# A GRU scan step: VectorE makes the rest of zh, z comes ahead of 1-z, TensorE's side work follows the candidate's products

### What is the reference?

```python
def step(h, inp):
    xz_t, xr_t, xc_t = inp
    z = jax.nn.sigmoid(xz_t + h @ Wwz.T + bwz)
    r = jax.nn.sigmoid(xr_t + h @ Wwr.T + bwr)
    c = jnp.tanh(xc_t + h * r @ Ww.T + bw)
    h_new = z * h + (1.0 - z) * c
    return (h_new, h_new)
h0 = jnp.zeros((b_, h_dim), x.dtype)
_, hs = jax.lax.scan(step, h0, (xz, xr, xc))
out = jax.nn.sigmoid(jnp.einsum('tbh,dh->btd', hs, Wo) + bo)
```

### What does the change do?

In a scan step GpSimd no longer computes zh_b; VectorE does, after omz and ahead of the two u_a, and waits there for GpSimd's zh. ScalarE computes z ahead of 1-z, and VectorE zh_a ahead of omz. TensorE runs both side slots of a step, each followed by its bias, after the candidate's products; before, the even slot ran beside the products with h_a, and its bias between those with rh_a.

```diff
--- before.py
+++ after.py
@@ -381,9 +381,6 @@
                     nc.gpsimd.tensor_tensor(rh[:, 0], r[:, 0], old[:, 0], ALU.mult).then_inc(g["rh"][0], 1)
                     pool.wait_ge(g["z"], now)
                     nc.gpsimd.tensor_tensor(zh[:], z[:], old, ALU.mult).then_inc(g["zh"], 1)
-                    pool.wait_ge(g["zh"], now)
-                    pool.wait_ge(g["zh_a"], now)
-                    nc.gpsimd.tensor_tensor(zh_b[:], zh[:], zh_a[:], ALU.subtract).then_inc(g["zh_b"], 1)
                     if s % GS == 1 and not (first and q == 0):
                         output(group(q), load, q)
 
@@ -445,9 +442,9 @@
                         act.wait_ge(g["r_pre"][m], now)
                         nc.scalar.activation(r[:, m], pre_r[q][m][:, k:k + B], ACT.Sigmoid).then_inc(g["r"][m], 1)
                     act.wait_ge(g["z_pre"], now)
+                    nc.scalar.activation(z[:], pre_z[q][:, :, k:k + B], ACT.Sigmoid).then_inc(g["z"], 1)
                     nc.scalar.activation(one_less_z[:], pre_z[q][:, :, k:k + B], ACT.Sigmoid, scale=-1.0).then_inc(
                         g["one_less_z"], 1)
-                    nc.scalar.activation(z[:], pre_z[q][:, :, k:k + B], ACT.Sigmoid).then_inc(g["z"], 1)
                     for m in range(KC):
                         act.wait_ge(g["c_pre"][m], now)
                         nc.scalar.activation(c[:, m], pre_c[q][m][:, k:k + B], ACT.Tanh).then_inc(g["c"][m], 1)
@@ -635,10 +632,13 @@
                             dve.wait_ge(g["rh_a"][0], now)
                         v.tensor_tensor(rh_b[:, m], rh[:, m], rh_a[:, m], ALU.subtract).then_inc(g["rh_b"][m], 1)
 
+                    dve.wait_ge(g["z"], now)
+                    v.tensor_tensor(zh_a[:], z[:], old, ALU.mult).then_inc(g["zh_a"], 1)
                     dve.wait_ge(g["one_less_z"], now)
                     v.tensor_tensor(omz[:], one_less_z[:], h_unit[:], ALU.mult).then_inc(g["omz"], 1)
-                    dve.wait_ge(g["z"], now)
-                    v.tensor_tensor(zh_a[:], z[:], old, ALU.mult).then_inc(g["zh_a"], 1)
+                    dve.wait_ge(g["zh"], now)
+                    dve.wait_ge(g["zh_a"], now)
+                    v.tensor_tensor(zh_b[:], zh[:], zh_a[:], ALU.subtract).then_inc(g["zh_b"], 1)
 
                     for m in range(KC):
                         dve.wait_ge(g["c"][m], now)
@@ -650,7 +650,6 @@
                         dve.wait_ge(g["u"][m], now)
                         v.tensor_tensor(u_b[:, m], u[:, m], u_a[:, m], ALU.subtract).then_inc(g["u_b"][m], 1)
 
-                    dve.wait_ge(g["zh"], now)
                     v.tensor_tensor(h_a[:], u[:], zh[:], ALU.add).then_inc(g["h_a"], 1)
                     v.tensor_tensor(new, u[:], zh[:], ALU.add).then_inc(g["h"], 1)
                     dve.wait_ge(g["h"], nxt)
@@ -841,22 +840,19 @@
 
                     recur_chunks(R, r_now, u_a, u_b, g["u_a"], g["u_b"], now, g["r_pre"], rest_of_zh, 1,
                                  ((0, 0), (1, 0), (0, 1), (1, 1)))
-                    if k > 0:
-                        side(2 * k)
                     pe.wait_ge(g["h_a"], now)
                     whole_state(Z, z_now, h_a)
-                    if k == 0:
-                        side(2 * k)
                     pe.wait_ge(g["h_b"], now)
                     last = whole_state(Z, z_now, h_b)
                     last.then_inc(g["z_pre"], 1)
                     pe.wait_ge(g["r"][KC - 1], now)
-                    recur_chunks(C, c_now, rh_a, rh_b, g["rh_a"], g["rh_b"], now, g["c_pre"], lambda: side_bias(2 * k), 0,
+                    recur_chunks(C, c_now, rh_a, rh_b, g["rh_a"], g["rh_b"], now, g["c_pre"], lambda: None, 0,
                                  ((0, 0), (0, 1), (1, 0), (1, 1)))
 
                     r_next = [pre_r[(s + 1) % BODY // GS][m][:, (s + 1) % GS * B:(s + 1) % GS * B + B] for m in range(KC)]
-                    side(2 * k + 1)
-                    side_bias(2 * k + 1)
+                    for slot in (2 * k, 2 * k + 1):
+                        side(slot)
+                        side_bias(slot)
                     pe.wait_ge(g["zh_a"], now)
                     for m in range(KC):
                         pe.wait_ge(g["c"][m], now)
```

### What did one profiled run look like?

How to read it: one execution, slowest core, us unless ns; L and a number is a source line. 1 busy time by engine, 2 the same in 40 slices (tenths; PEclk the granted TensorE clock), 3 DMA queues, 4 the chain that set the end, 5 groups by cost and what they waited for, 6 DMA issues and landing times.

```text
span 2031.4 us, 102253 instructions
## 1 busy us (share of the span) xinstructions
PE 1856.9 (91%) x38986; PEld 1663.6 (82%) x38986; DVE 1637.8 (81%) x9579; ACT 738.8 (36%) x3618; POOL 870.8 (43%) x2278
## 2 busy tenths in 40 slices
PE   4999999998898999999999999899999999999988
PEld 3787888886797888888888888788888888888888
DVE  5877777776797888888888888878888888888887
ACT  1545454545233333333333333333333333333333
POOL 5666666661243333333333333333333333333333
PEclk8999999999999999999999999999999999999999
DMA  2111111110000000000000000000000000000000
GB/s 59 33 40 34 39 34 40 32 41 18 16 17 14 14 14 17 14 14 17 14 14 16 15 14 17 14 14 14 15 16 14 16 15 14 16 15 14 16 15 14
DMA packets 56238, 41.55 MB, mean 20 GB/s; under 512 B 3732, under 2 KB 53426, under 8 KB 55864
## 3 DMA queue, kind: packets, MB, share of 16 engines
q1 hardware_dynamic: 51768, 27.11, 4.6%
q0 software_dynamic: 4096, 8.46, 2.0%
HBM read 18.78 MB, written 16.78 MB: 18 GB/s over the span
## 4 chain that ended last, share of the span: by engine, by line
PE 61%; issue 9%; DVE 6%; ACT 1%; POOL 1%; DMA 0%; POOLq 0%; DVEq 0%
PE bank L744 61%; DVE u_b L651 3%; DVE u L648 2%; DVE u_a L647 2%; ACT c L453 1%; POOL rstd L349 0%; DMA emb<-table,ids_now 0%; POOL emb L311 0%; DVE xf L583 0%; PE bank L669 0%; ACT scan_x L406 0%; POOLq L55 0%; POOLq L179 0%; POOL scales L369 0%; POOL gwork L334 0%
## 5 line engine op out<-in xcount | busy, mean ns | idle before, releaser
L446 ACT ACTIVATE r<-bank 128x32 f32<-128x32 f32 x1024 | 153.0, 198 | 690.3 <-PE bank L744 690.3
L744 PE MATMUL bank<-scan_x,w_x 128*128 (+1 forms) x1548 | 372.9, 324 | 1.1 <-ACT scan_x L406 1.1
L381 POOL TENSOR_TENSOR rh<-r,h 128x32 f32<-128x32 f32 x512 | 134.4, 262 | 536.1 <-ACT r L446 536.1
L383 POOL TENSOR_TENSOR zh<-z,h 128x64 f32<-128x64 f32 x512 | 195.8, 383 | 369.4 <-ACT z L450 369.4
L744 PE MATMUL bank<-u_a,w_h 128*128 128x32 f16 x4096 | 211.4, 179 | 112.0 <-issue 111.7
L629 DVE TENSOR_TENSOR rh_a<-r,h 128x32 f16<-128x32 f32 x1024 | 181.5, 219 | 127.6 <-ACT r L446 120.8
L744 PEld LDWEIGHTS bank<-u_a,w_h 128*128 128x128 f16 x4096 | 167.2, 97 | 117.5 <-issue 114.6
L744 PEld LDWEIGHTS bank<-scan_x,w_x 128*128 128x128 f32 x1548 | 239.3, 195 | 1.8 <-ACT scan_x L406 1.5
L648 DVE TENSOR_TENSOR u<-c,omz 128x32 f32<-128x32 f32 x1024 | 240.0, 234 | 0.1
L744 PE MATMUL bank<-u_b,w_h 128*128 128x32 f16 x4096 | 207.9, 179 | 10.9
L448 ACT ACTIVATE one_less_z<-bank 128x64 f32<-128x64 f32 x512 | 115.0, 225 | 278.5 <-PE bank L744 278.5
(11 more groups left out here) (112 smaller groups left out, 4427.3 us busy)
## 6 DMA issues: line engine op xcount, KB each, us to landing
residual_scratch<-h SPq DMA_DIRECT2D x32, 256.0 KB, 2.4
res<-residual_scratch SPq DMA_DIRECT2D x128, 64.0 KB
out<-fin SPq DMA_DIRECT2D x128, 64.0 KB
emb<-table,ids_now POOLq DMA_INDIRECT x128, 2.8
w_h_in<-whT SPq DMA_DIRECT2D x1, 768.0 KB, 5.5
w_x<-wxT SPq DMA_DIRECT2D x1, 384.0 KB, 3.9
w_expert_in<-expert_wT SPq DMA_DIRECT2D x1, 320.0 KB, 3.0
const<-consts SPq DMA_DIRECT2D x1, 131.5 KB, 2.5
```

Source lines behind the costliest of these rows:

```text
L381: nc.gpsimd.tensor_tensor(rh[:, 0], r[:, 0], old[:, 0], ALU.mult).then_inc(g["rh"][0], 1)
L383: nc.gpsimd.tensor_tensor(zh[:], z[:], old, ALU.mult).then_inc(g["zh"], 1)
L446: nc.scalar.activation(r[:, m], pre_r[q][m][:, k:k + B], ACT.Sigmoid).then_inc(g["r"][m], 1)
L744: return mm(dst, w, x, start=first, stop=last, skip_group_check=True)
```

### How long did it take before?

| | |
|---|---|
| time, median of 3 runs | 2031.42 us (2030.15 to 2033.73) |
| the profiled execution's own time: its span | 2031.4 us |
| TensorE (PE) busy | 1856.9 us, 91% |
| VectorE (DVE) busy | 1637.8 us, 81% |
| GpSimd (POOL) busy | 870.8 us, 43% |
| ScalarE (ACT) busy | 738.8 us, 36% |
| mean granted TensorE clock | 0.950 |
| VectorE's u and u_a, for each half | 234 and 195 ns, 1024 times each |
| GpSimd's zh and zh_b | 383 and 340 ns, 512 times each |

### Faster or slower?

Run time went up by 1.2%.

The kernel after takes 2057.29 us (median of 4 runs, 2056.12 to 2058.69), the kernel before 2032.58 us (2030.15 to 2034.06) beside it. The ratio is 1.0119, with a 95% interval from 1.0104 to 1.0133: 24.7 us slower. The forecast was 2076 us, slower, in a range from 2048 to 2098.

A forecast was written before the change was run, and what follows sets the result against it. It took the chain from r to rh_b, then TensorE's work behind it, to bound the step: 1.06 + 0.72 + 0.42 + 0.52 = 2.72 us, mean 2.70. The 0.09 more times 512 is 46 us: 2076 us, 8 in 10 within 2048 to 2098.

The forecast's parts named there:

- everything behind the moved product must still run before the next r: In the scan step: a second side product moves behind rh_b, and TensorE must run all behind it before the next r.
- the start of rh_b stays where it is: In the scan step: r, rh and rh_b set when rh_b starts, not TensorE; r to rh_b's end 1.06 us, before 1.09.
- The rival: In the scan: without the side product ahead, rh_b ends about 0.13 us earlier; step 2.59, kernel 2022 us; chance of faster 0.17.
- ahead of h_b TensorE will idle: In the scan step: TensorE waits ahead of h_b, since VectorE starts h_b only as r starts (1202.51 and 1202.52).
- zh_b comes earlier and a wait of TensorE goes: Ahead of TensorE's zh_b products: about 0.22 us of waiting, partly for GpSimd's zh_b, is removed.
- zh_b on VectorE delays u_a by about 0.1, which costs nothing much: On VectorE in the scan step: u_a comes about 0.1 us later, but TensorE only comes to it later still.
- a mean step of 2.70 us, 0.09 more than 2.61, times 512 steps, is 46 us: Over the whole scan: the mean step grows by 0.09 us to 2.70, which times 512 is 46 us.
- the base: The scan before the change: 512 steps of about 2.61 us, from two steps of 2.62 and 2.60.
- the new ordinary step: The scan step with two sides and biases: 1.06 plus 0.72 plus 0.42 plus 0.52 us, 2.72 in all.
- the first step of a group: The scan step with one bias: forecast at 2.66 us.

### Why was the prediction right in its direction and too large in its size?

**The main cause.** The change moved a second side product of TensorE, 0.35 us with its bias (two take 0.69), from a place where it filled a wait to a place where everything waits behind it. The forecast rested on just this: everything behind the moved product must still run before the next r. The move alone, with nothing else of the change, makes the kernel 30 us slower (2058.12 us, ratio 1.0149), somewhat more than the whole change (24.7 us, 1.0119). Leaving out six bias products of 0.06 us for each four steps saves 0.09 us per sixteen steps in the kernel before and 0.68 in the kernel after, the stall at the loop's turn taken out: TensorE's work did not end the step before, and does now. The mechanism holds.

(The scan is a loop whose turn is 16 steps in four groups of four. The stall is a stretch of about 4 us in the last step of a turn in which TensorE does nothing.)

**The step: the start of rh_b stays where it is.** Right, to 0.04 us. The block of rh_b starts 0.84 us after r in the kernel after and 0.88 before, and the first side product behind it starts 1.08 us after r in both. The rival, that TensorE's order sets the end of rh_b and the kernel becomes faster (2022 us), fell with it.

**The step: ahead of h_b TensorE will idle.** Right: the blocks of h_b, rh_a and rh_b start 0.40 and 0.27 us apart, and a block costs 0.20.

**The step: zh_b comes earlier and a wait of TensorE goes.** The wait goes, but not by VectorE's zh_b. Before, zh_b's block started 0.32 us after u_a's; after, 0.20. With TensorE's order changed alone and GpSimd still making zh_b it is 0.20 too, and zh_b is done 0.38 us before TensorE comes to it.

**The step: zh_b on VectorE delays u_a by about 0.1, which costs nothing much.** Right for this combination. In all steps of a turn but one, u_a starts 1.45 to 1.53 us after r, where it was 1.45 in an ordinary step, and TensorE takes it at 1.98 in an ordinary step; in the fourth step of the first group it starts at 1.65. This is only right because the other half of the change is there. With VectorE making zh_b and z ahead of 1-z but TensorE's order left alone, the kernel takes 2087.82 us, 60 us more: h_b's products and with them z come 0.2 us later, zh_b starts at 1.50 instead of 1.27 to 1.38, and TensorE waits for u_a. The two halves do not add up; TensorE's move hides most of what VectorE's would cost. And one step gains by VectorE's half: with GpSimd still making zh_b the step with the output addition takes 2.84 us, with VectorE making it 2.74.

**The step that failed: a mean step of 2.70 us, 0.09 more than 2.61, times 512 steps, is 46 us.** The sixteen steps of a turn grew by 0.52 us without the stall, 0.03 each, and by 0.86 with it, 0.05 each. Two terms were mis-sized.

First, the base. 2.61 us was read from two neighbouring steps and taken for all. One step in four took 2.85, because GpSimd's output addition (0.51 us) runs beside VectorE's u_b, which then takes 0.55 us instead of 0.30, and in the kernel before VectorE is on the chain. With the addition cut to one column the step takes 2.61 and the kernel before falls to 2007.69 us. In the kernel after TensorE comes to u_b later, and most of the hold is hidden: in the second and fourth group that step fell from 2.85 to 2.74, where the forecast had it rise by 0.11. With the short addition in both kernels the change costs 41.5 us (2049.23 less 2007.69), near the forecast 46; with the full one 24.7. That is where the largest part of the expected loss went.

Second, the new ordinary step is 2.67 us, not 2.72, and the first step of a group 2.56 to 2.64, not 2.66: two sides and biases took 0.69 instead of 0.72, and the blocks behind them 0.20 each.

Against these work costs that the forecast did not have. In the third group of every turn the addition holds VectorE's u instead (0.43 us, not 0.18), ahead of the second u_a, and that step takes 3.03 us. In the last step of a turn the time outside the stall grew by 0.24 us, not by the 0.06 of an ordinary step. And the stall itself grew from 4.07 to 4.41 us, some 10 us in all. The forecast overlooked it altogether, though 30 stalls stand in the page of the kernel before as 111.7 us of idle time of TensorE ahead of u_a with no releaser; it took the scan for 512 x 2.61 us (1336), when it lasts 1500 us. In every trace TensorE resumes about 1.6 us after a 16 KB instruction packet has landed, and after the change this packet takes 1.77 us instead of 1.24; why it does stays open. So does the share of z ahead of 1-z, which was not run alone.

That the time lies within the stated range, 2048 to 2098, owes something to luck: without the stall's 10 us it would have been about 2047 us (an estimate, 2057.29 less 10).

**In sum:** without the stall, 0.52 us per sixteen steps, 17 us, come from the steps. TensorE's order alone adds 0.74 there; the other half of the change gives back what the step with the output addition then no longer costs, less its own price in the third group.

### What carries over to other kernels?

Filler work on an engine is free only while it stands in a wait. Before moving it behind the last wait of a loop, add up all that the engine must then do from there to the next turn, and compare it with the chain. Take the base from a whole period of the loop, with its odd steps and its jump back, and not from one clean step: a cost that sits on one engine's chain can vanish when another engine becomes the limit, and that is a part of the change's price. Two halves of a change that alone cost 30 and 60 us may cost 25 together.

### What did the runs show of the hardware?

**VectorE's instructions take longer beside GpSimd's.** Two subtractions on VectorE (128x32 each) take 0.30 us alone and 0.55 beside a GpSimd addition of 128x128, and its product omz 0.23 us alone and 0.34 beside GpSimd's zh. The Trainium skill, GPSIMD Engine Reference, section 1 (Specifications), says that the SBUF interfaces of GpSimd are shared with VectorE, with contention for VectorE instructions that are in a 2-port mode or have two SBUF inputs. The traces agree, since all of these have two; the 0.25 us is from the traces.

**TensorE stands still at the loop's jump back.** It does so for 3.6 to 4.2 us on average, start to start of its products, in eight kernels of 16 steps a turn, while all that it waits for on other engines is done. It resumes 1.59 us (standard deviation 0.10, 240 stalls) after one 16 KB packet of the instruction queue q8 has landed. That it waits for this packet is read from the times; no run tested it.

**TensorE's clock falls in the loop's stall.** The table of stretches, kernel after (columns: us, then busy us and instructions of PE, PEld, DVE, ACT and POOL, the granted clock, DMA share and GB/s):

```profile
1281.50:1285.70 4.20, 0.41 (x11) 0.30 (x8) 1.04 (x8) 0.00 (x0) 0.00 (x0) 0.72 0.04 8
1285.70:1289.00 3.30, 3.20 (x69) 3.06 (x70) 2.26 (x17) 0.93 (x6) 0.65 (x2) 0.50 0.03 7
1289.00:1292.00 3.00, 2.93 (x88) 2.80 (x85) 2.24 (x15) 1.14 (x7) 0.97 (x3) 0.80 0.02 5
1292.00:1310.00 18.00, 17.77 (x474) 16.82 (x471) 16.99 (x114) 6.58 (x43) 4.90 (x16) 1.00 0.07 19
```

After 3.81 us without work the granted clock is 0.50, the level of 1.2 GHz, and it is back at 1.00 (2.4 GHz) some steps on. The first two steps of a turn take 6.07 us after and 6.19 before, where the first two steps of the second group take 5.38 and 5.46. That is about 0.7 us a turn beside the stall itself, in both kernels; that the lower clock is all of it was not tested.
